# Attention and output projection of a transformer layer in one block, with reciprocals per batch and one bias matmul

**Profile.** The page is one execution under the profiler, slowest core; times in us unless marked ns, Lnnn a source line. Parts: engine busy times, 40 slices in busy tenths (PEclk is TensorE's granted clock), DMA queues, the critical chain, the costliest instruction groups (busy, mean ns, idle before and its releaser), DMA issues. The chain is left out here.

```text
span 1205.8 us, 18169 instructions
## 1 busy us (share of the span) xinstructions
PE 1067.0 (88%) x6495; PEld 704.8 (58%) x6518; DVE 759.2 (63%) x1312; ACT 518.7 (43%) x885; POOL 650.1 (54%) x355
## 2 busy tenths in 40 slices
PE   5999999999159999999999998409999499999798
PEld 4888888888136566666666664206666244444343
DVE  5666555664058757777777771024998577777785
ACT  3322222322104657776676667221220355654553
POOL 2443445532524979999999999713444212200273
PEclk9999999999657989999999999758999699999899
DMA  5978767766497968886888600283999534200776
GB/s 209 313 256 261 219 225 260 265 187 208 126 210 166 233 146 182 180 190 147 183 182 191 148 23 29 69 259 92 278 278 255 142 131 166 70 1 1 286 255 210
DMA packets 128748, 218.02 MB, mean 181 GB/s; under 512 B 29223, under 2 KB 54567, under 8 KB 127464
## 3 DMA queue, kind: packets, MB, share of 16 engines
q1 hardware_dynamic: 128680, 217.12, 63.9%
HBM read 134.76 MB, written 77.74 MB: 176 GB/s over the span
## 5 line engine op out<-in xcount | busy, mean ns | idle before, releaser
L619 ACT ACTIVATE a_probs<-a_st 128x512 f32<-128x512 f32 (+2 forms) x512 | 233.6, 535 | 127.3 <-PE a_st L734 95.9
L580 POOL TENSOR_TENSOR a_prob_sums<-a_probs 128x2048 f32<-128x2048 f32 x48 | 220.0, 4584 | 51.7 <-ACT a_probs L619 42.5
L659 DVE TENSOR_REDUCE a_max<-a_work 128x2 f32<-128x512 f32 x192 | 123.2, 684 | 58.0 <-PE a_work L705 57.8
L734 PE MATMUL a_st<-a_q_stack,a_k_stack 97*128 97x512 f32 x384 | 147.8, 428 | 8.1 <-DMA a_q_stack<-a_max_rows 4.2
L705 PE MATMUL a_work<-a_k_stack,a_q_stack 96*128 96x256 f32 x384 | 85.8, 318 | 37.1 <-DMA a_q_stack<-q_split 37.1
L710 PE MATMUL a_work<-a_k_stack,a_q_stack 96*128 96x512 f32 (+1 forms) x256 | 115.3, 464 | 0.0
L656 DVE CUSTOM_DVE_ANT_0 a_masked_scores<-a_work,kept_mask 128x384 f32<-128x384 f32 (+1 forms) x128 | 79.5, 621 | 53.1 <-PE a_work L710 53.0
L705 PEld LDWEIGHTS a_work<-a_k_stack,a_q_stack 96*128 96x128 f32 x384 | 70.4, 206 | 58.8 <-DMA a_q_stack<-q_split 37.8
L659 DVE TENSOR_REDUCE a_max_parts<-a_work 128x1 f32<-128x512 f32 x128 | 88.0, 688 | 24.9 <-PE a_work L710 21.0
L1301 POOL TENSOR_TENSOR d_out<-d_out,kept_ffn_x 128x512 f32<-128x512 f32 x28 | 42.6, 1547 | 97.7 <-DVE d_out L1328 97.7
L224 POOL TENSOR_SCALAR p_x<-p_x,p_neg_mean,p_rstd 128x512 f32<-128x512 f32 x32 | 28.1, 889 | 123.3 <-DVE p_rstd L329 123.3
(11 more groups left out here) (172 smaller groups left out, 2275.1 us busy)
## 6 DMA issues: line engine op xcount, KB each, us to landing
a_k_stack<-k_split SPq DMA_DIRECT2D x48, 512.0 KB, 8.1
a_q_stack<-q_split SPq DMA_DIRECT2D x48, 512.0 KB, 14.1
kept_ffn_x<-x_scratch SPq DMA_DIRECT2D x14, 1024.0 KB, 7.9
p_c<-in_ctx_dram SPq DMA_DIRECT2D x8, 1024.0 KB, 8.7
p_x<-in_x_dram SPq DMA_DIRECT2D x8, 1024.0 KB, 10.9
v_scratch<-p_v_stage SPq DMA_DIRECT2D x16, 512.0 KB, 9.0
k_split<-p_stage_hi SPq DMA_DIRECT2D x16, 512.0 KB, 4.1
k_split<-p_stage_lo SPq DMA_DIRECT2D x16, 512.0 KB, 5.0
```

Source lines behind the costliest of these rows:

```text
L580: pool.tensor_tensor(PP[u % 2][:], PR[2 * c % 4][:], PR[(2 * c + 1) % 4][:], ALU.add).then_inc(paired, 1)
L619: act.activation(PR[kt % 4][:, j, 0:w], STB[:, n % NST, 0:w], ACT.Exp, scale=SCALE).then_inc(edone, 1)
L659: dve.tensor_reduce(out, src, AX.X, ALU.max).then_inc(wfree, 1)
L734: op = pe.matmul(out.rearrange("p (c t) -> p c t", t=SIT), keys, q, start=True, stop=True)
```

**Timings so far.**

| | before |
|---|---|
| time, median of 3 | 1208.06 us (1207.03 to 1208.68) |
| the profiled execution's own time, its span | 1207.62 us, 1205.8 us |
| mean granted TensorE clock | 0.936 |
| TensorE busy | 1067.0 us (88%) |
| VectorE, ScalarE, GpSimd busy | 759.2, 518.7, 650.1 us |
| DMA | 218.02 MB, 181 GB/s over the span |

**Reference program.**

```python
scores = jnp.einsum('bhqd,bhkd->bhqk', qh, kh) * scale
scores = jnp.where(mask, scores, -jnp.inf)   # 768 image rows: own third of the images;
                                             # 256 text rows: all images, causal over text
out = jnp.einsum('bhqk,bhkd->bhqd', softmax(scores), vh)
x = x + out.reshape(B, N, C) @ Wo + bo       # attention, output projection, residual
x = x + ffn(layernorm(x))                    # int8-like fake quantisation, silu(gate) * up, down
```

**Patch.**

`attend` and `output` become one block, `attend_output`, with no barrier between them. Their tiles lie at set places of two arenas, so that tiles of the projection take the place of stacks that are no longer read (and the FFN's tiles that of attention's). Further:

- Denominators and reciprocals are laid out per batch; those of batches 0 to 2 are inverted and stored during later groups, those of batch 3 during the projection.
- `wo` is loaded after the scores of group 12, the first two chunks of outputs and x after those of groups 13 and 14; `wo`, the bias and chunk 0 are split during the last groups.
- In groups 14 and 15 GpSimd no longer folds the text sums; TensorE makes the text denominators from each pair sum and each diagonal tile instead.
- The bias is one matmul of 33 rows (high in row 0, low in row 32), at the end of each tile instead of two one-row matmuls at its start.
- The loops of the projection are written out. The wait for the stores of the FFN's row scales moves from the end of `project` to where those scales are loaded again. `down` rounds into two smaller int8 tiles.

```diff
 # project, sync
-            sp.wait_ge(fsc, 48)
 # attend_output, memory
+        KS = [mem.stack(f"a_keys{i}", i, 0, 0, [P, HG, N], F32R) for i in range(4)]
+        RAW, WH = mem.stack("a_wo_raw", 0, 0, 0, [P, KT, C]), mem.stack("a_wo_hi", 0, 0, TILE, [P, KT, C], F32R)
+        OT = [mem.stack("a_o0", 1, 0, 0, [P, KT, CH]), mem.stack("a_o1", 2, 0, TILE, [P, KT, CH])]
+        BK = s.ps("banks", [P, 8, 512])
+        STB, WB, IB, TB = BK[:, 0:NST], BK[:, NST:NST + NWK], BK[:, 6], BK[:, 7]
...
 # sync, in the loop over the groups
                 store(i, 0)
+                if i > G and i % G == 1:
+                    store_recs(i // G - 1)
                 store(i, 1)
+                sp.wait_ge(stfull, HG * NKT * (i + 1))
                 if i + 4 < NGRP:
-                    sp.wait_ge(stfull, HG * NKT * (i + 1))
                     load_stacks(i + 4)
+                if i == NGRP - 4:
+                    load_wo()
+                if i in (NGRP - 3, NGRP - 2):
+                    load_o(i - NGRP + 3)
+                    load_x(i - NGRP + 3)
                 store(i, 2)
                 store(i, 3)
+                if i >= G and i % G == 0:
+                    load_dens(i // G - 1)
...
 # sync, after the groups
+            load_dens(BATCH - 1)
+            lo_ready(sp, 0)
+            load_o(2)
...
+            for n in range(NCH):
+                u = n % 2
+                if n + 3 < NCH:
+                    if n == 2:
+                        store_recs(BATCH - 1)
+                    lo_ready(sp, n + 1)
+                    load_o(n + 3)
+                sp.wait_ge(kept, n + 1)
+                sp.dma_start(rows(x1s, n), X1[u]).then_inc(xout[u], 16)
+                if n + 2 < NCH:
+                    load_x(n + 2)
+                if n in (3, 4):
+                    sp.dma_start_transpose((F.wg, F.wu)[n - 3], gu_q[n - 3]).then_inc(ldf, 16)
+                if n == 5:
+                    sp.wait_ge(K.fsc, 48)
...
 # gpsimd
-                if c:
+                if c and i < FOLDED:
                     text = PP[u % 2][:, :, SIT:]
                     pool.tensor_tensor(text, text, PP[1 - u % 2][:, :, SIT:], ALU.add).then_inc(folded, 1)
...
+            lo(1)
+            for n in range(NCH):
+                if n + 2 < NCH:
+                    lo(n + 2)
+                norm(n)
...
 # scalar, in the loop over the groups
+                    if i == FOLDED and kt == 1:
+                        act.wait_ge(ldw, 16)
+                        act.activation(WH, RAW, ACT.Copy).then_inc(whi, 1)
...
+                    if i == FOLDED + 1 and kt == 4:
+                        hi(0)
...
 # vector, in the loop over the groups and after it
+                    if i > G and i % G == 1 and kt == 2:
+                        invert(i // G - 1)
+            dve.wait_ge(whi, 1)
+            dve.tensor_tensor(WL, RAW, f32(WH), ALU.subtract).then_inc(wsplit, 1)
...
+            divide(0)
+            divide(1)
+            dve.wait_ge(ohi, 1)
+            dve.tensor_tensor(OL[0], OT[0], f32(OH[0]), ALU.subtract).then_inc(olo_first, 1)
+            for n in range(NCH):
+                chunk(n)
+                if n:
+                    chunk_largest(n - 1)
+                if n == 1:
+                    invert(BATCH - 1)
...
 # tensor
+                if i >= FOLDED and not wi:
+                    op = denominators(TB, p, slice(0, wt))
...
+            def chunk(n, items):
+                u = n % 2
+                for t in range(TT):
...
+                    for k in range(KT):
+                        for a, w in ((OH, WH), (OL, WH), (OH, WL)):
+                            pe.matmul(out, a[u][:, k, t * P:(t + 1) * P], w[:, k, :], start=k == 0 and a is OH and w is WH,
+                                      stop=False)
...
+                    pe.matmul(out, ONE, BIAS, start=False, stop=True).then_inc(full, 1)
...
-                        pe.matmul(out, ONE[:], BH[:], start=True, stop=False)
-                        pe.matmul(out, ONE[:], BL[:], start=False, stop=False)
```

More of the change, by code:

```diff
@@ L452, in _, with emit_rstd @@
                 step(b, u, u == 1)
+def emit_rstd(dve, LN, var, rstd, lnv, lnd, chain, at, n):
+    dve.tensor_scalar(LN[:, 0, :], var, EPS, None, ALU.add).then_inc(lnv, 1)
+    dve.wait_ge(lnd, n)
+    dve.reciprocal(LN[:, 2, :], LN[:, 1, :]).then_inc(chain, 1)
+    dve.wait_ge(chain, at + 1)
+    dve.tensor_tensor(LN[:, 3, :], LN[:, 2, :], LN[:, 2, :], ALU.mult).then_inc(chain, 1)
+    dve.wait_ge(chain, at + 2)
+    dve.tensor_tensor(LN[:, 4, :], LN[:, 3, :], LN[:, 0, :], ALU.mult).then_inc(chain, 1)
+    dve.wait_ge(chain, at + 3)
+    dve.tensor_scalar(LN[:, 5, :], LN[:, 4, :], -0.5, 1.5, ALU.mult, ALU.add).then_inc(chain, 1)
+    dve.wait_ge(chain, at + 4)
+    return dve.tensor_tensor(rstd, LN[:, 5, :], LN[:, 2, :], ALU.mult)
 S_ITEMS = 7
@@ L462, with __init__, place, stack @@
 NST, NWK = 3, 3
-def attend(nc, K, qs, ks, vs, os_, dens):
+STACK, TILE = HG * N, KT * C
+GROUPS = ((0, 4), (4, 8), (8, IT))
+RES = 6
+class Memory:
+    def __init__(self, s):
+        self.nc, self.at = s.nc, {}
+        for name, words in (("arena_a", RES * IT * CH), ("arena_b", 9 * TILE)):
+            s.sb(name, [P, words])
+            self.at[name] = s.nc.sbuf_base - 4 * words
+    def place(self, name, arena, word, shape, dt=F32):
+        return self.nc.alloc_sbuf_tensor_at(name, shape, dt, offset=self.at[arena] + 4 * word)[:]
+    def stack(self, name, i, half, word, shape, dt=F32):
+        return self.place(name, "arena_a", (2 * i + half) * STACK + word, shape, dt)
+    def rest(self, name, word, shape, dt=F32):
+        return self.place(name, "arena_a", 8 * STACK + word, shape, dt)
+    def over(self, name, word, shape, dt=F32):
+        return self.place(name, "arena_b", word, shape, dt)
@@ new lines, in attend_output @@
+        QS = [mem.stack(f"a_queries{i}", i, 1, 0, [P, HG, N], F32R) for i in range(4)]
+        VG = [mem.over(f"a_values{i}", i * TILE // 2, [P, NKT, P]) for i in range(4)]
+        PR = [mem.over(f"a_probs{i}", (2 + i) * TILE, [P, HG, 512]) for i in range(4)]
+        PP = [mem.over(f"a_pair_sums{i}", (6 + i) * TILE, [P, HG, 512]) for i in range(2)]
+        OE = [mem.over(f"a_out_stage{i}", 8 * TILE + i * 512, [P, 2, SIT]) for i in range(4)]
+        MS, NMR = mem.rest("a_masked_scores", 0, [P, 512]), mem.rest("a_shift_rows", 512, [HG * NKT, P], F32R)
@@ new lines, in attend_output @@
+        WL = mem.stack("a_wo_lo", 0, 1, 0, [P, KT, C], F32R)
+        BR, BT, BIAS = (mem.stack(f"a_bias{i}", 0, 1, TILE + i * C, [DH + 1, C], dt) for i, dt in enumerate((F32, F32R, F32R)))
+        ONER, ONE = (mem.stack(f"a_one_rows{i}", 0, 1, TILE + 3 * C + i * P, [DH + 1, P], dt) for i, dt in enumerate((F32, F32R)))
+        OT = [mem.stack("a_o0", 1, 0, 0, [P, KT, CH]), mem.stack("a_o1", 2, 0, TILE, [P, KT, CH])]
+        RB = [mem.stack("a_recs_spread0", 1, 0, TILE, [P, KT, CH]), mem.stack("a_recs_spread1", 2, 1, 0, [P, KT, CH])]
@@ new lines, in attend_output @@
+        X = [mem.stack("a_x0", 1, 1, 0, [P, TT, C]), mem.stack("a_x1", 2, 1, TILE, [P, TT, C])]
+        OH = [mem.stack("a_o_hi0", 1, 1, TILE, [P, KT, CH], F32R), mem.stack("a_o_hi1", 3, 0, 0, [P, KT, CH], F32R)]
+        OL = [mem.stack("a_o_lo0", 2, 0, 0, [P, KT, CH], F32R), mem.stack("a_o_lo1", 3, 0, TILE, [P, KT, CH], F32R)]
+        X1 = [mem.stack(f"a_x1_sum{u}", 3, 1, u * TILE, [P, TT, C]) for u in range(2)]
+        XN = F.x
+        ST, MV, LN = s.sb("stats", [P, TT, 6]), s.sb("mean_var", [P, TT, 2]), s.sb("ln", [P, 6, TT])
@@ L486, in attend @@
+        NM = [mem.rest(f"a_neg_mean{u}", 992 + 8 * u, [P, TT]) for u in range(2)]
+        RS = [mem.rest(f"a_rstd{u}", 1008 + 8 * u, [P, TT]) for u in range(2)]
         stk = [s.sem(f"stack{i}") for i in range(4)]
@@ L496, in attend @@
         oout = [s.sem(f"out_stored{i}") for i in range(4)]
+        ldw, ldb, whi, wsplit = s.sem("wo_loaded"), s.sem("bo_loaded"), s.sem("wo_hi_done"), s.sem("wo_split")
+        bset, bhi, blo, onec = s.sem("bias_rows_set"), s.sem("bo_hi_done"), s.sem("bo_split"), s.sem("one_rows")
+        ldx = [s.sem(f"x_loaded{u}") for u in range(2)]
+        ldo = [s.sem(f"o_loaded{u}") for u in range(2)]
+        dloaded, drec, rstored = s.sem("dens_loaded"), s.sem("dens_inverted"), s.sem("reciprocals_stored")
+        odiv, ohi, olo_first, olo = s.sem("o_divided"), s.sem("o_hi"), s.sem("o_lo_first"), s.sem("o_lo")
+        full, free = s.sem("bank_full"), s.sem("bank_free")
+        chain, lnv, lnd, lnr = s.sem("dve_chain"), s.sem("ln_var"), s.sem("ln_sd"), s.sem("ln_rstd")
+        kept, xn, amd = s.sem("stats_kept"), s.sem("x1_normed"), s.sem("largest_done")
+        xout = [s.sem(f"x1_stored{u}") for u in range(2)]
+        ldf, ldk, sig = s.sem("ffn_loaded"), s.sem("clips_loaded"), s.sem("sigmoids_done")
         blk = s.block()
@@ L502, in attend @@
         FOLDS = 4
+        FOLDED = NGRP - 2
+        OLOADS = 16 * (1 + HG)
+        CHAIN = 3 + 4
```

(144 more changed lines are left out.)

363 lines of the change are left out of this document (97 added, 266 removed).

**Predicted.** The change acts at three places, at two of which no engine computes: 38.5 + 3 + 7 + 6 + 7 = 61 us, less about 4 for copies and waits, about 57 us; forecast 1151 us, 8 times in 10 between 1139 and 1168.

**Effect.** The edit saved 4.2% of the run time.

The changed kernel takes 1158.24 us (median of 4, 1157.98 to 1158.30) against 1207.80 us for the kernel before (median of 4): a ratio of 0.9583, 95% interval 0.9562 to 0.9603, or 49.6 us less.

The account below looks back on a forecast made before the run.

Parts of the forecast that it names:

- 38.5 + 3 us: Seam between attention and projection: early reciprocals, `wo` and two chunks remove TensorE's 38.5 us idle; a high clock saves 3 us.
- not waiting for the stores of the row scales: Seam before attention: waiting for the scale stores only much later brings the first stack loads forward by about 6 us.
- The slower way that the forecast named: In-order queue waits for a batch's reciprocals, starving stack loads: about 15 us per batch, 1215 us; slower at all 0.03.
- The folds' term: Last two groups: without GpSimd's text folds the last group's tail is about 6 us shorter, the group before 1 to 2.
- the size of the copies: Last groups: copies and waits added there cost about 4 us.
- one bias matmul instead of two: Projection: up to 0.4 us for each of 32 tiles, 13 us; counted as 7 with VectorE and DMA engines nearly full.

**Why the prediction was right, and where it was too high.**

The forecast was 1151 us (1139 to 1168); 1158.24 us were measured, so 49.6 us were gained where 57 had been forecast.

**The main cause.** Of the 49.6 us, 41.1 come from the seam between attention and projection. Before, TensorE stood still for 38.5 us there, and its first tile ran at the lower clock: from its last denominator to the first finished tile it took 45.1 us, after the change 4.0 us. The forecast put 38.5 + 3 us on it, and this step holds. Most of it comes of loading and splitting `wo` and two chunks while the last groups still compute: with those loads and splits put behind the last group, everything else as changed, TensorE was idle again for 32.2 us, the same stretch took 38.2 us, and the kernel 26.7 us more (less than the stretch, since the last two groups were 6.4 us shorter without the early work). That kernel has no barrier either, so the barrier can be no more than a part of the 7.0 us between 38.2 and 45.1; what makes up these 7.0 us is open. What fills the gap in that kernel is 7 MB of loads at 252 GB/s. The changed kernel moves them under groups in which the DMA engines had been only 0.07 to 0.09 busy (690 to 765 us before). With the first batch inverted late as well, the stretch stayed at 38.1 us: the reciprocals per batch are the condition for loading early rather than a gain of their own at this seam.

**The seam before attention.** Forecast: 6 us from not waiting for the stores of the row scales. Measured: the first stack load issues 7.5 us earlier, the first maxima start 4.5 us earlier, and group 13 is 6.5 us ahead. That the small descriptors still being stored hold up the loads behind them would explain the smaller gain at the maxima; no run shows it. With the wait put back the kernel took 5.8 us more. Right in cause and size, within a scatter of some microseconds between traces. The slower way that the forecast named, a queue that waits for a batch's reciprocals and starves the stack loads, did not show: nothing of the gain was lost between the first maxima and group 13.

**The last two groups.** Forecast: folds taken from GpSimd gain 6 us in the tail and 1 in the group before, and copies cost 4: 3 us net. Measured: 0.1 us net. The folds' term fits: with the casts moved from ScalarE to VectorE the two groups took 44.8 us instead of the 51.3 us before, though no run put the folds back alone. The step that failed is the size of the copies, 6.4 us instead of 4. ScalarE's casts last 3.45 us, but they stand ahead of exponentials that TensorE's next scores need, so TensorE waited 3.6 us and then ran at a granted clock of 0.57 over 730 to 742 us. Moving the casts alone took 6.3 us off the kernel.

**The projection.** Forecast: 7 us from one bias matmul instead of two. Measured: 1.7 us within the first chunk and 0.6 us in the five that follow (79.0 us against 79.6), which is within the scatter between traces. This is the step that failed outright: I saw VectorE busy 27.1 of 30 us and halved the gain, instead of asking which engine's chain closes the loop. VectorE's does. In a steady chunk of 15.0 us it is busy for 14.5 and never waits longer than 0.3 us, while TensorE needs 13.4 (four tiles of 3.34 us) and waits 1.4 us for the next chunk's split, so time taken from TensorE is hidden. That split on GpSimd is late because VectorE's division ahead of it is. The kernel before had the same order: chunks of 15.3 and 15.8 us in turn, against 14.3 us of TensorE. Undoing the bias change alone left the five chunks at 78.1 us. VectorE's chunk is so long because a negation of 128 x 4 numbers takes 3.8 us: it begins inside GpSimd's 4.6 us split and ends with it. With that split made by VectorE itself, in 2.3 us, the negation took 0.17 us, a steady chunk 13.45 us, and the kernel 5.8 us less. The Trainium skill, page "SBUF — State Buffer", section "Terms", says that VectorE and GpSimd share a pair of SBUF ports which is locked exclusively for a full instruction, so that the loser waits and does not share. The trace agrees: 822.35 us against 822.32 us for the two ends. At 13.45 us a chunk TensorE's 13.4 us are the limit, so there the second bias matmul, of 391 ns a tile, would show; no run has both.

**The sum.** The forecast's terms add up to 57.5 us, written as 57. The last groups fell 2.9 us short, the projection 4.7 and its seam 0.4, and the seam before attention gave 0.5 more: 50.0 us at the projection's sixth store. The FFN behind it took 0.4 us longer. So the total came close because the largest term was right, and the two that failed were small.

**What to carry to other kernels.**

At a seam between stages, ask first what the DMA engines do in the last groups: if they are idle, the next stage's first loads belong there, and whatever those loads depend on has to be made early enough. Work hung into the tail of a stage should go to an engine that the chain there does not run through; 3.45 us of casts on ScalarE, between scores and exponentials, cost 6.3 us. Before crediting a saving on one engine, take one period of the loop and see which engine has no gap in it; and read the longest of its small operations, because a busy engine may be a held-up one.

**What the runs showed of the hardware.**

- A small VectorE operation can be held for most of a GpSimd operation on two SBUF inputs: 3.8 of 4.6 us, instead of 0.17 us, for a negation of 128x4 float32, and the profile counts it as busy. The statistics' aggregation (four in 0.38 us from 818.11 us) ran unhindered inside the same GpSimd operation, so not every operation is held.
- After 3.6 us in which TensorE waited, the granted clock was at its lower level (1.2 GHz) for most of twelve microseconds in a stage where TensorE is only partly busy: 0.57 over 730 to 742 us, against 1.00 in the kernel without that wait.
- Stores of the FFN's row scales as single values kept the queue waiting from 316 to 326 us, while the DMA engines were hardly busy (0.09 of their time over 316 to 321 us, 0.00 over 321 to 326 us). Loads issued behind them without a wait moved 156 GB/s over 321 to 326 us, but the first maxima gained only 4.5 of the 7.5 us.
